# Expert weights applied at the eviction, gathers that add in place, and a split column sum in the attention

### What does this kernel compute?

```python
# second layer, attention: 16 heads of 128, batches of 256 tokens
scores = jnp.einsum('bhqd,bhkd->bhqk', q, k) / jnp.sqrt(jnp.float32(D_HEAD))
probs = jax.nn.softmax(scores, axis=-1)
values = jnp.einsum('bhqk,bhkd->bhkd', probs, v)
out = jnp.einsum('bsf,fh->bsh', values, w_o)
# second layer, feed-forward
gate = jax.lax.ragged_dot(xs, w_gate, group_sizes)
up = jax.lax.ragged_dot(xs, w_up, group_sizes)
down = jax.lax.ragged_dot(jax.nn.silu(gate) * up, w_down, group_sizes)
routed = (down[unsort].reshape(T, K, H) * tkw[..., None]).sum(axis=1)
shared = jax.nn.silu(x @ sw_gate) * (x @ sw_up) @ sw_down
x = x + s * silu(routed + shared)
```

### What was edited?

In the routed stage the `slot_weights` steps go. The routing weights are stored beside the normalised tokens in DRAM, in rows of 288 in place of 256 values, and come with the gather; each tile's weight column is copied out and applied as the tile is evicted to `y`. Each gather of the attention now adds into its tile of `f` by itself, and the mixing on VectorE goes.

The attention is unrolled, and its 64 steps go in four quads: four heads on the same 512 tokens follow each other, their projections add up in PSUM, and VectorE adds to `s1` once in four steps. The probabilities are split in two float32r parts; their column sums, by a 128x128 matrix of ones, come out on all partitions, and multiply the values before these are split. Column sums and values lag two steps, the projection three. Eight heads' split weights are kept in place of two; the first four raw heads are loaded while the routed stage runs. ScalarE makes the high parts, GpSimd the low parts of weights and values. The gate is computed with tanh, in four parts from step 51 on.

```diff
-        def slot_weights(k):
-
-            r = slice(2 * k, 2 * k + 2)
-            by_slot = lambda z: routed[z][:, r].unsqueeze(2).to_broadcast([P, 2, 8, 32])
-            keys = routed["best_key"][:, r].unsqueeze(3).to_broadcast([P, 2, 8, 32])
-            wait(dve, matched, 3 * k)
-            dve.tensor_tensor(match[:], by_slot("key"), keys, ALU.is_equal).then_inc(matched, 1)
-            dve.wait_ge(matched, 3 * k + 1)
-            dve.tensor_tensor(match[:], match[:], by_slot("chosen"), ALU.mult).then_inc(matched, 1)
-            dve.wait_ge(matched, 3 * k + 2)
-            dve.tensor_reduce(routed["weights"][:, r], match[:], AX.X, ALU.add).then_inc(matched, 1)
-
...
                 dve.wait_ge(sil_ok, b.n + 1)
+                dve.tensor_copy(weight[:, b.k % 4:b.k % 4 + 1], xg[:, b.q, bass.ds(owner_of(dve, regs, b) + 256, 1)])
...
-                dve.tensor_copy(y[:, b.yq], psD[b.k % 2][:, 0:256]).then_inc(y_ok, 1)
+                dve.tensor_scalar(y[:, b.yq], psD[b.k % 2][:, 0:256], weight[:, b.k % 4:b.k % 4 + 1], None, ALU.mult).then_inc(y_ok, 1)
...
+        for q in range(4):
+            sp.dma_start(raw[:, q], heads[q]).then_inc(routed["raw_in"][q % 2], 16)
...
+QUADS = 4
+STEPS = 64
+MIXED_BY = 58
+RECENT = 4
...
+        self.quad, self.g = n // 16, n % 16 // 4
+        self.head = 4 * self.quad + n % 4
+        self.slot = self.head % 8
+        self.turn = 4 * self.quad + self.g
+        self.opens, self.closes = n % 4 == 0, n % 4 == 3
...
+        def values_lo(s):
+            pool.wait_ge(vshi_ok, s.n + 1)
+            pool.tensor_tensor(vslo[:, s.n % 2], vs[:], vshi[:, s.n % 2].bitcast(F32), ALU.subtract).then_inc(vslo_ok, 1)
+
+        def gather(m):
+            tile, k = source_of(m)
+            wait(pool, gathered[m % RECENT], 16 * (m // RECENT))
+            pool.indirect_dma_start(f[:, tile], None, routed["y_dram"], bass.IndirectOffsetOnAxis(ap=routed["slots"][:, tile, k:k + 1], axis=0),
+                                    compute_op=ALU.add).then_inc(gathered[m % RECENT], 16)
...
-        def column_sums(s):
-
-            pe.wait_ge(probs_ok, s.n + 1)
-            wait(pe, csum_ok, s.n)
-            for c in range(4):
-                last = mm(psC[:, c:c + 1], probs[:, c // 2, P * (c % 2):P * (c % 2 + 1)], one[:], start=True, stop=True)
-            last.then_inc(c_ok, 1)
...
+        def column_sums(s):
+
+            wait(pe, csum_ok, s.n)
+            pe.wait_ge(plo_ok, s.n + 1)
+            mm(psC[:], ones[:], phi[:], start=True, stop=False)
+            mm(psC[:], ones[:], plo[:], start=False, stop=True).then_inc(c_ok, 1)
+
+        def out_proj(s):
+            pe.wait_ge(vslo_ok, s.n + 1)
+            if s.opens:
+                wait(pe, acc_ok, s.turn)
+            wo = (slice(None), s.slot, slice(768, 1024))
+            for i in range(4):
+                tok = (slice(None), s.n % 2, slice(P * i, P * i + P))
+                last = split3(mm, psO[i // 2][:, 256 * (i % 2):256 * (i % 2) + 256], vshi[tok], vslo[tok], whi[wo], wlo[wo],
+                              s.opens and i % 2 == 0, s.closes, True)
+            last.then_inc(o_ok, 1)
+
+        pe.wait_ge(ones_ok, 1)
+        for n in range(STEPS + 3):
+            if real(n):
+                queries(real(n))
+                keys(real(n))
+            if real(n - 2):
+                column_sums(real(n - 2))
+                values(real(n - 2))
+            if real(n - 3):
+                out_proj(real(n - 3))
+            if real(n):
+                scores(real(n))
...
+        weights_hi(0)
+        for n in range(STEPS + 3):
+            if real(n - 1):
+                exps(real(n - 1))
+            if 1 <= n + 1 < 4:
+                weights_hi(n + 1)
+            if real(n):
+                queries_hi(real(n))
+                keys_hi(real(n))
+            if real(n - 2):
+                copy_sums(real(n - 2))
+            if real(n - 1):
+                first_probs(real(n - 1))
+            if real(n - 2):
+                values_hi(real(n - 2))
+            if real(n - 1):
+                probs_hi(real(n - 1))
+            for head in range(4, NH):
+                if split_step(head) == n:
+                    weights_hi(head)
+            if n in gate_step:
+                gate_tanh(gate_step.index(n))
...
+        def accumulate(s):
+
+            dve.wait_ge(o_ok, s.n + 1)
+            for h in range(2):
+                dst = tiles(s1, s.g, h)
+                if s.quad == 0:
+                    m = dve.tensor_copy(dst, psO[h][:])
+                else:
+                    m = dve.tensor_tensor(dst, psO[h][:], dst, ALU.add)
+            m.then_inc(acc_ok, 1)
...
+        def scale_values(s):
+            dve.wait_ge(csum_ok, s.n + 1)
+            dve.wait_ge(v_ok, s.n + 1)
+            wait(dve, vslo_ok, s.n)
+            dve.tensor_tensor(vs[:], psV[:], csum[:], ALU.mult).then_inc(vs_ok, 1)
...
-        def accumulate(s):
-
-            dve.wait_ge(c_ok, s.n + 1)
-            dve.wait_ge(acc_ok, s.n + 1)
-            dve.tensor_copy(csum[:], psC[:, 0:4]).then_inc(csum_ok, 1)
-            dve.wait_ge(csum_ok, s.n + 1)
-            dve.wait_ge(o_ok, s.n + 1)
-            for i in range(4):
-                dst = s1[:, 4 * s.g + i]
-                m = dve.scalar_tensor_tensor(dst, psO[i // 2][:, 256 * (i % 2):256 * (i % 2) + 256], csum[:, i:i + 1], dst, ALU.mult, ALU.add)
-            m.then_inc(acc_ok, 1)
...
-        def mix_in(s):
-
-            if s.g == 0:
-                dve.wait_ge(gw_ok, s.head + 1)
-                wait(dve, f_ok, s.head - 1)
-            for j in range(2):
-                q = (2 * s.k + j) % 4
-                dve.wait_ge(gathered[q], 16 * (4 * s.i + s.k // 2 + 1))
-                col = gw[:, s.par, 2 * s.g + j:2 * s.g + j + 1]
-                if s.g == 0 and j == 0:
-                    dve.tensor_scalar(mix[:, s.par], yg[:, q], col, None, ALU.mult).then_inc(mixed, 1)
-                else:
-                    dve.wait_ge(mixed, 2 * s.n + j)
-                    dve.scalar_tensor_tensor(mix[:, s.par], yg[:, q], col, mix[:, s.par], ALU.mult, ALU.add).then_inc(mixed, 1)
...
+        first_weights_lo(0)
+        for n in range(STEPS + 4):
+            if real(n - 1):
+                row_max(real(n - 1))
+            if real(n - 2):
+                probs_lo(real(n - 2))
+            if real(n - 4) and real(n - 4).closes:
+                accumulate(real(n - 4))
+            if 1 <= n + 1 < 4:
+                first_weights_lo(n + 1)
+            if real(n - 1):
+                reciprocals(real(n - 1))
+            if real(n):
+                queries_lo(real(n))
+                keys_lo(real(n))
+            if real(n - 2):
+                scale_values(real(n - 2))
+            if real(n - 1):
+                add_probs(real(n - 1))
+            for g in range(4):
+                if n == gate_step[g] + 1:
+                    gate(g)
+                if n == 55 + 4 * g:
+                    product(g, 0)
+                    product(g, 1)
+        dve.wait_ge(x2_dma, 16 * 9)
```

More of the change, by code:

```diff
@@ L16 @@
 NBLK = 160
+ROW = 288
 RING = 8
@@ L738, in normalise_and_route @@
     rest = sb("rest", [P, NT, NE])
-    chosen = routed["chosen"]
+    chosen = sb("chosen", [P, NT, NE])
     total = sb("total", [P, NT])
@@ L1124, in _, with raw_heads @@
         dve.tensor_copy(routed["ids"][:], psX[1][:, 0:NBLK])
+def raw_heads(routed):
+    return routed["scratch_or_raw"][:].rearrange("p (s n) -> p s n", s=4)
 class Tile:
@@ L1150, in routed_experts @@
     w, ids, owner = routed["w"], routed["ids"], routed["owner"]
-    xg = sb("xg", [P, RING, 256])
+    raw = raw_heads(routed)
+    xg = sb("xg", [P, RING, ROW])
+    weight = sb("slot_weight", [P, 4])
     xT = sb("xT", [P, 2, 256])
@@ L1286, in _, with __init__, gathers_by, source_of @@
             sp.wait_ge(stored[q], 16 * (NBLK // 4))
-POOL_SUMS = 4
-class Step:
[L1295 to L1303, removed]
+        for q in range(2):
+            sp.wait_ge(routed["raw_in"][q], 32)
+QUADS = 4
+STEPS = 64
+MIXED_BY = 58
+RECENT = 4
+class Step:
+    def __init__(self, n):
+        self.n = n
+        self.quad, self.g = n // 16, n % 16 // 4
[3 more added lines that the diff above has]
+        self.opens, self.closes = n % 4 == 0, n % 4 == 3
+def gathers_by(n):
+    return 0 if n < 0 else min(128, -(-128 * (n + 1) // MIXED_BY))
+def source_of(m):
+    return 4 * (m // 32) + m % 4, m % 32 // 4
+def split_step(head):
+    return 16 * (head // 4 - 1) + 4 + 3 * (head % 4)
 def attention1(nc, ctx, t, xhi, xlo, s1, f, x2, x2_dram, routed, args, out):
-    NH, NP = 16, 8
+    NH = 16
     SCALE = 128.0 ** -0.5
@@ L1341, in attention1 @@
[L1341 to L1350, removed]
@@ L1357, in attention1 @@
-    block = ctx.enter_context(nc.Block())
[L1359 to L1368, removed]
+    first = sb("probs_first", [P, 512])
+    probs = sb("probs", [P, 512])
+    phi = sb("probs_hi", [P, 512], F32R)
+    plo = sb("probs_lo", [P, 512], F32R)
```

(198 more changed lines are left out.)

185 lines of the change are left out of this document (64 added, 121 removed).

### What does the profiler show before the change?

The page is one execution under the profiler, slowest core; times in us unless marked ns, Lnnn a source line. Parts: engine busy times, 40 slices in busy tenths (PEclk is TensorE's granted clock), DMA queues, the critical chain, the costliest instruction groups (busy, mean ns, idle before and its releaser), DMA issues. The chain is left out here.

```text
span 1410.8 us, 28967 instructions
## 1 busy us (share of the span) xinstructions
PE 1250.9 (89%) x8690; PEld 1147.7 (81%) x8691; DVE 1027.8 (73%) x2375; ACT 688.0 (49%) x2083; POOL 491.9 (35%) x486
## 2 busy tenths in 40 slices
PE   1599999999996678899999969999999999999995
PEld 0599999999996456799999858888888888888884
DVE  5366666666664697866666658888888888888888
ACT  2265656565563346344444435555555555455544
POOL 6111111111111323566666513333343334333432
PEclk8699999999998788999999989999999999999998
DMA  5220221122111900455555851111111111111102
GB/s 184 75 70 22 69 84 50 33 81 82 35 55 51 404 17 20 134 170 170 170 167 171 141 168 45 46 46 45 45 45 45 45 45 48 41 45 46 35 26 71
DMA packets 82475, 117.88 MB, mean 84 GB/s; under 512 B 12272, under 2 KB 66160, under 8 KB 82416
## 3 DMA queue, kind: packets, MB, share of 16 engines
q1 hardware_dynamic: 66528, 77.33, 16.4%
q0 software_dynamic: 13824, 37.77, 10.7%
q10 hardware_dynamic: 2064, 2.10, 0.4%
HBM read 81.50 MB, written 35.65 MB: 83 GB/s over the span
## 5 line engine op out<-in xcount | busy, mean ns | idle before, releaser
L1414 POOL DMA_INDIRECT yg<-y_scratch,gidx x128 | 122.4, 956 | 343.6 <-DVE mix L1585 321.0
L1518 ACT ACTIVATE e<-psS,negmax 128x256 f32<-128x256 f32 x256 | 118.0, 473 | 240.8 <-DVE negmax L1594 240.8
L1189 POOL DMA_INDIRECT xg<-xn_scratch,ids x160 | 154.3, 964 | 105.4 <-PE psXr L1202 89.6
L1211 PE MATMUL psGr<-xT,wgu 128*128 128x128 f32 x1280 | 172.0, 278 | 8.5 <-ACT xT L1231 7.2
L1211 PEld LDWEIGHTS psGr<-xT,wgu 128*128 128x128 f32 x1280 | 157.5, 194 | 11.0 <-ACT xT L1231 8.6
L582 POOL TENSOR_TENSOR hlo<-hid,hhi 128x256 fp32r<-128x256 f32 x64 | 47.2, 737 | 339.3 <-ACT hhi L393 339.3
L376 ACT ACTIVATE e<-psS,negmax 128x128 f32<-128x128 f32 x128 | 47.0, 368 | 161.0 <-DVE negmax L487 156.9
L1594 DVE TENSOR_REDUCE negmax<-psS 128x2 f32<-128x512 f32 x128 | 88.5, 691 | 48.6 <-PE psS L693 47.0
L1553 DVE SCALAR_TENSOR_TENSOR probs<-e,rden,probs_first 128x256 f32<-128x256 f32 x128 | 93.5, 771 | 21.0 <-ACT probs_first L1523 20.1
L1569 DVE SCALAR_TENSOR_TENSOR s<-psO,csum,s 128x256 f32<-128x256 f32 x256 | 106.2, 477 | 2.3
L1220 PE MATMUL psDr<-expert_w,hid_r 128*128 x320 | 96.5, 383 | 0.4 <-DVE hid_r L1265 0.4
(11 more groups left out here) (278 smaller groups left out, 4342.1 us busy)
## 6 DMA issues: line engine op xcount, KB each, us to landing
y_scratch<-y SPq DMA_DIRECT2D x160, 128.0 KB, 1.7
expert_w<-in_experts SPq DMA_DIRECT2D x4, 3072.0 KB, 24.9
raw_head<-in_heads SPq DMA_DIRECT2D x16, 512.0 KB, 3.3
q_stack<-qk_scratch SPq DMA_DIRECT2D x96, 64.0 KB, 2.5
k_stack<-qk_scratch SPq DMA_DIRECT2D x96, 64.0 KB, 2.3
qk_scratch<-qch SPq DMA_DIRECT2D x8, 512.0 KB, 3.0
qk_scratch<-kch SPq DMA_DIRECT2D x8, 512.0 KB, 3.2
xg<-xn_scratch,ids POOLq DMA_INDIRECT x160, 3.0
```

Of the source, the lines that this page charges most:

```text
L1189: pool.indirect_dma_start(xg[:, n % RING], None, routed["xn_dram"], bass.IndirectOffsetOnAxis(ap=ids[:, n:n + 1], axis=0)).then_inc(gather ...
L1211: m = pe.matmul(psG[b.k % 2][:, P * j:P * (j + 1)], wgu[:, b.k % 2, 256 * c + P * j:256 * c + P * (j + 1)], xT[:, b.k % 2, c * P:(c + 1) * ...
L1414: pool.indirect_dma_start(yg[:, q], None, routed["y_dram"], bass.IndirectOffsetOnAxis(ap=gidx[:, s.par, 2 * s.g + j:2 * s.g + j + 1], axis ...
L1518: m = act.activation(e[:, c], psS[b][:, 256 * i:256 * i + 256], ACT.Exp, bias=negmax[:, c:c + 1], accum_out=den[:, c:c + 1])
```

### What were the times without the change?

| | |
|---|---|
| time, median of 3 (lowest to highest) | 1408.08 us (1405.96 to 1412.36) |
| the profiled execution: its time, its span | 1412.6 us, 1410.8 us |
| busy share PE, DVE, ACT, POOL | 89%, 73%, 49%, 35% |
| attention: first matmul, end of the last scores | 832.1 us, 1389.7 us |
| busy in 900 to 1000: PE, DVE, ACT, POOL | 95.37, 83.22, 48.97, 39.11 us |
| one 512-column float32r matmul to the next (PE) | 0.23 us |
| VectorE in the attention, one `negmax`, `k_lo`, `probs` half | 691, 680, 784 ns |
| ScalarE in the attention, one `e`, `k_hi`, `probs_first` half | 473, 598, 502 ns |
| GpSimd, issue of one gather | 0.95 us |

### What did the forecast say?

TensorE was taken to set the pace where the change acts. From 1408 us, 65 for the attention, 8 for the routed stage and 4 ahead of the attention came off, summing to 1331; the forecast was 1333 us, range 1308 to 1366.

### Faster or slower?

Faster: a run takes 4.5% less time than it did.

The kernel takes 1345.42 us (median of 4 runs, 1344.51 to 1346.1) against 1409.12 us before (median of 4), a ratio of 0.9547 with a 95% interval of 0.9524 to 0.9571. The time lies inside the predicted range and 12 us above the predicted value.

What follows compares the result with a forecast made beforehand.

Steps and rivals of the forecast that it cites:

- TensorE as the bound in the attention: Attention's 64 steps: TensorE sets the pace, about 95% busy at 8.7 us a step.
- The work of a step: Attention, full-clock step: 7.87 us less 0.81 for float32 column sums plus 0.46 for two 512-column matmuls, giving 7.5 us.
- The waits for the probabilities and the clock they cost: Attention: column sums two steps behind the probabilities end TensorE's waits, and the granted clock rises from 0.93 to about 0.98.
- 7.7 us a step and 65 us for the attention: Attention: 64 steps of 7.7 us take 493 us in place of 558, a gain of 65.
- small losses: Attention: unspecified losses that take the step from 7.5 to 7.7 us.
- VectorE at about 6 us a step and under TensorE: Attention: without scaled accumulations and mixing VectorE takes about 6 us a step, ScalarE about 6.5 to 7, both under 7.5.
- Routed stage: First eight routed tiles: without slot weights their spacing of 2.9 us, against 1.54 elsewhere, goes, saving some 8 us.
- The gap ahead of the attention: Before the attention's first matmul: 8.64 us shrink by about 4, because the first weights are already loaded.
- The end: Last 21 us keep their length: gates are done earlier, but the last step passes three lagging stages.
- The way to the other side: Attention: late adding gathers make GpSimd hold the pipeline, 32 rounds of 18 us, about 1430 us; chance of slower 0.05.

### Why was the prediction right?

The main cause of the measured gain: in the attention, a slow pair of additions on VectorE no longer stops TensorE, and the waits and the lower clock that it brought are gone, 35 of the attention's 62 us once the waits of the kernel after are set against them. The other 28 us are the shorter TensorE work of a step. Before the change, once a head GpSimd split that head's weights in two operations of 2.4 us, and VectorE's additions of the probabilities beside them took 3.39 in place of 0.88 us. TensorE's column sums waited 1.45 us for them, the low parts of queries and keys came late behind them, the granted clock fell from 1.00 to 0.50, and one step in four took 9.95 in place of 7.87 us, with up to 10.73 for the one behind it. With GpSimd's splits cut to 32 of 1,024 columns, and nothing else changed, the kernel before took 1361.4 in place of 1410.0 us, with the clock at 1.00. That is 49 us and not 35, because the kernel after has waits of its own, 19 us in all. The kernel after does not need GpSimd's relief: with the high parts put back on GpSimd the additions took 3.50 us again in ten steps, TensorE waited 0.55 us for them, and the time stayed at 1345.1 us. Its order of work absorbs additions of that length. In two further steps of that run they took 5.32 us, TensorE waited 2.38 us, and the steps took 10.05 and 11.62 us. Which part of the new order does it (the low parts of queries and keys ahead of the additions, column sums two steps behind, or 3.3 us of TensorE work between keys and scores) was not tried apart.

The Trainium skill's page "SBUF — State Buffer", section "Who interferes with whom", says that a VectorE operation with both inputs in SBUF and a GpSimd operation that reads SBUF exclude each other, the later one waiting for the earlier. By that rule the traces agree: the additions, which have two SBUF inputs, took 3.39 us beside GpSimd's splits and ended 0.27 us behind the second of them, while the low part of the keys, with one input in PSUM, took 0.69 us beside a split of 3.00 us in the kernel after with the high parts put back on GpSimd.

Point by point:

- TensorE as the bound in the attention: right. With 0.46 us of matmuls added to each step of the kernel after, 29.4 us in all, the time rose by 28 to 31 us.
- The work of a step, 7.87 us less the float32 column sums plus two wide matmuls, put at 7.5 us: 7.44 us measured, worth 28 us over 64 steps. Right.
- The waits for the probabilities and the clock they cost: right that they would go. The clock was put at 0.98 and is 1.00 in the attention from 900 to 1300 us. The reason given was too general: the waits were put down to the place of the column sums, and nothing was said of GpSimd, which made the additions late in one step of four.
- 7.7 us a step and 65 us for the attention: 7.74 us and 62.3 us. That it came so close is in part luck: the 0.2 us of small losses had no row behind them. The 0.3 us above the clean step are mostly waits of up to 0.91 us for VectorE's low part of the probabilities, which now runs into GpSimd itself: 2.83 in place of 0.68 us in such a step.
- VectorE at about 6 us a step and under TensorE: right, 76 us in 100, or 5.9 us a step. Its relief brought nothing, though. With the mixing cut to 8 of 256 columns the kernel before took 1411.2 us (ratio 1.0001), and with the work of the mixing put back the kernel after took 1349.5 us, 4 to 5 more. ScalarE came to 5.8 us a step, less than the 6.5 to 7 forecast.
- Routed stage, put at 8 us: 5.8 us. The forecast's own figures, eight tiles 2.91 - 1.54 us apart too far, give 11. The first tiles do run 1.54 us apart, and the twelfth begins 18.0 in place of 28.0 us behind the first, 10 us gained; 4 of them are lost again later. Toward the end of the stage TensorE stood still 2.19, 0.63, 0.44 and 0.26 us ahead of gate products, where it had stood still 1.34 and 0.67; the cause of that was not tried.
- The gap ahead of the attention, put at 4 us: 3.2 us.
- The end, said to keep its length: 23.9 in place of 21.4 us. This step of the forecast failed: it set the lagging stages of the last step against the earlier gates as equal, and the end grew by 2.5 us. In it TensorE waits 3.19 and 2.06 us for the low part of the probabilities and 1.44 us for that of the values, both of lagging stages. What the earlier gates save was not tried apart.
- The way to the other side, late gathers that add into their tiles, with 18 us for each round of four: it did not come. They land after 3.9 us (median). Its price was off too: 576 us of attention with the other terms give 1414 us, not 1430.

Together the misses in size (2.7, 2.2, 0.8 and 2.5 us) make 8 of the 12 us between the forecast of 1333 us and the 1345.4 us measured. Another 4.4 us lie in the profiled executions, whose spans differ by 68.1 us where the medians differ by 63.7. The kernel before has a median of 1409.1 us where the forecast began at 1408, the stretch ahead of the routed stage grew by 0.6 us, and the forecast stands 2 us above its own sum of 1331.

### What carries over to other kernels?

Before counting an engine's busy share, look in the timeline for the one step in several in which an operation takes a multiple of its usual time, and at what another engine does beside it: cutting 5 us in 100 from VectorE brought nothing here, while one collision a head cost 49 us. Such a collision need not be removed if the order of work leaves room for it between the slow operation and TensorE: additions of 3.50 us then held TensorE for 0.55 us in place of 1.45. The room has an end: additions of 5.32 us still held it for 2.38 us. And move a stage only with what it covers: putting the column sums behind the scores uncovered the low parts of the keys and cost 36 us.

### What did the runs show of the hardware?

- The length of a wait of TensorE alone did not tell what the clock would do. After the change the column sums waited up to 0.91 us in 14 of 45 steps between 900 and 1250 us, and the granted clock stayed 1.00. Before, a wait of 1.45 us, followed by the eight one-column passes, went with a fall to 0.50, and one of 0.95 us (up to 854.74 us) with a granted clock of 0.54 between 857 and 860 us. In the kernel after with the high parts put back on GpSimd, TensorE waited 2.38 us twice: behind the first wait (up to 868.48 us) the clock was 1.00 between 869 and 872 us, behind the second (up to 1061.88 us) it was 0.57 between 1062 and 1066 us. What else decides was not tried.
- Two VectorE additions of 128x256 with both inputs in SBUF, 0.88 us by themselves, took 3.39 us beside two GpSimd operations of 128x1024 of 2.4 us each, and in another run 3.50 to 5.32 us beside two of 3.0 and 2.5 us. Why the same pair cost once more and once less was not tried.
- A gather that adds into its tile cost GpSimd 1,606 ns to issue, a plain one 956 ns, on average over 128 each.
- Four float32 column sums with one output column each took 0.81 us of TensorE, more than two float32r matmuls of 512 columns (0.46 us) that also give the sums on all partitions.
